# A hand-written order for the last two token groups, and other issue times for gathers and weight loads, in a transformer layer with routed experts

## The diff under test

Group 7's t2 steps, group 6's and 7's shared-expert steps and their routing steps are called in an order written out by hand. A down step is split into its matmuls (`dn_mm`) and its addition on VectorE (`dn_add`). One down projection of group 6 stands before the last router, two stand between the last group's choice steps and its count, and the fourth and the whole shared expert of group 7 stand after its scatters. The read of `meta` is placed directly behind the scatters. The first half of layer one waits for blocks 0 to 2 alone. A gather for expert e+2 is issued right after the transpose that frees its buffer. The weight loads of experts 1, 2 and 3 wait for gathers to have landed.

```diff
-            vec(lambda e: e.tensor_tensor(w2v, tp[:, :], sm[:, :], ALU.mult), k_id)
+            K["w12", g] = vec(lambda e: e.tensor_tensor(w2v, tp[:, :], sm[:, :], ALU.mult), k_id)
...
-                in_=ext[:, 2 * t:2 * t + 2], in_offset=None), K["pos", g], k_id, k_pad)
+                in_=ext[:, 2 * t:2 * t + 2], in_offset=None), K["pos", g],
+                K["w12", g], k_id, k_pad)
...
-    def b_steps(g):
+    def b_steps(g, apart=False):
+
...
-        def dn(t, i, h):
+        held = {}
+
+        def dn_mm(i, h):
...
-            k = p.op("tensor", f, [K["sgu", g, x] for x in range(4)], K["wdn"], w)
-            K["dn", g] = k
+            K["dn", g] = p.op("tensor", f, [K["sgu", g, x] for x in range(4)], K["wdn"], w)
+            held[i, h] = kb, bank, K["dn", g]
+
+        def dn_add(i, h):
+            kb, bank, k = held[i, h]
+            t = 2 * g + i
             x = xr[t % NX]
...
+        if apart:
+            for fn in (dn_mm, dn_add):
+                steps += [lambda i=i, h=h, fn=fn: fn(i, h) for i in range(2) for h in range(2)]
+            return steps
         for i in range(2):
             for h in range(2):
-                steps.append(lambda i=i, h=h: dn(2 * g + i, i, h))
+                steps.append(lambda i=i, h=h: (dn_mm(i, h), dn_add(i, h)))
...
-    merged(t2_steps(NG - 1), b_steps(NG - 2), r_steps(NG - 2))
+    (_, turn, bc0, bc1, bc2, bc3, om00, om01, ln2a0, om10, ln2b0, om11, ln2a1, tr20, ln2b1, rt0,
+     tr21, rt1) = t2_steps(NG - 1)
+    gu60, gu61, gu62, gu63, *dn6 = b_steps(NG - 2, True)
+    gu70, gu71, gu72, gu73, *dn7 = b_steps(NG - 1)
+    first6, choose6, choose26, weights6, weights26, count6, ranks6, places6, rows6, *sct6 = r_steps(NG - 2)
+    for f in (first6, choose6, gu60, choose26, turn, bc0, bc1, bc2, bc3, gu61, gu62, om00, om01,
+              weights6, count6, om10, ln2a0, om11, ln2b0, ln2a1, gu63, tr20, ln2b1, ranks6, rt0, tr21,
+              places6, dn6[0], rows6, weights26, dn6[4], rt1):
+        f()
+    for f in sct6:
+        f()
     end_2 = [p.now("tensor", "vector", "scalar"), K["x2o", NT - 1], K["x2o", NT - 2]]
-    ew_ready(1, end_2)
-    rl = r_steps(NG - 1)
-    bl = b_steps(NG - 1)
-    merged(rl[:9], bl[:4])
-    merged(rl[9:], bl[4:])
+    first7, choose7, choose27, weights7, weights27, count7, ranks7, places7, rows7, *sct7 = r_steps(NG - 1)
+    for f in (first7, choose7, choose27, dn6[1], dn6[2], weights7, count7, ranks7, places7, rows7,
+              weights27):
+        f()
+    for f in sct7:
+        f()
+    k_meta = p.dma("sync", s_meta, lambda e: e.dma_start(
+        out=meta[:, :].rearrange("p (b c) -> p b c", c=2), in_=metad[:, 0:EB * NE, :]), K["sct"])
     vecf = K["r"]
+    for f in (dn6[3], *dn6[5:], gu70, gu71, gu72, gu73, *dn7):
+        f()
...
-    k_meta = p.dma("sync", s_meta, lambda e: e.dma_start(
-        out=meta[:, :].rearrange("p (b c) -> p b c", c=2), in_=metad[:, 0:EB * NE, :]), K["sct"])
...
-        k = p.op("tensor", f, [K["xst", e_, i] for i in range(EB)], k_ew[e_, 0], w)
+        k = p.op("tensor", f, [K["xst", e_, i] for i in range(HC * c // 128, (HC * c + HC - 1) // 128 + 1)],
+                 k_ew[e_, 0], w)
...
     for i in range(EB):
         gather(0, i)
-    for i in range(EB):
+    ew_ready(1, end_2, K["xs", 0, EB - 1])
+    for i in range((EB + 1) // 2):
         flip(0, i)
         gather(1, i)
-    for q in (2, 3):
-        ew_ready(q, end_b)
+    ew_ready(2, end_b, K["xs", 1, (EB + 1) // 2 - 1])
...
                 l1(e_, c, f_)
                 m = 8 * c + f_
-                if e_ + 1 < NE and m % 3 == 2:
-                    flip(e_ + 1, m // 3)
+                if e_ == 0 and m in (1, 3):
+                    i = EB // 2 + (m + 1) // 2
+                    flip(0, i)
+                    gather(1, i)
+                    if i == EB - 1:
+                        ew_ready(3, K["xs", 1, i])
+                n = (m - 6) // 2 if e_ == 0 else m // 3
+                if e_ + 1 < NE and (m >= 6 and m % 2 == 1 if e_ == 0 else m % 3 == 2):
+                    flip(e_ + 1, n)
+                    if e_ + 2 < NE:
+                        gather(e_ + 2, n)
         for i in range(EB):
             l2(e_, i)
-            if e_ + 2 < NE:
-                gather(e_ + 2, i)
```

## The computation

```python
def _attn(x, wq, wk, wv, w1, w2, gn_scale, gn_bias):      # 16 heads of 64
    scores = einsum('bsnd,btnd->bnst', q, k) * D[None]    # D: decay, causal
    ret = einsum('bnst,btnd->bsnd', scores, v)
    norm = (ret - mean) / sqrt(var + 1e-05) * gn_scale + gn_bias
    gate = x @ w1
    return (gate * sigmoid(gate) + norm) @ w2

def _moe_forward(xf, router_w, w1, w2, shared_gate_up, shared_down, shared_gate_w):
    probs = softmax(xf @ router_w)
    topw, topi = top_k(probs, 2)
    combine = zeros((n, E)).at[arange(n)[:, None], topi].add(topw)
    h = silu(einsum('nd,edf->nef', xf, w1))               # D = F = 1024, E = 8
    routed = einsum('ne,ned->nd', combine, einsum('nef,efd->ned', h, w2))
    gate, up = split(xf @ shared_gate_up)
    shared = sigmoid(xf @ shared_gate_w) * (silu(gate) * up @ shared_down)
    return routed + shared

x = x + _attn(layernorm(x), ...)
x = x + _moe_forward(layernorm(x), ...)
```

## Baseline

| | us |
|---|---|
| median of 3 runs | 910.3 (906.92 to 912.39) |
| the profiled execution | 905.02 |
| its span, slowest core (core 7) | 903.5 |
| spans of the eight cores | 895.3 to 903.5 |
| TensorE matmul busy | 728.6 (81%) |
| VectorE busy | 319.7 (35%) |
| ScalarE busy | 291.0 (32%) |
| GpSimd busy | 248.1 (27%) |
| granted TensorE clock, mean | 0.908 |

### One profiled run, no edit

How to read it: one execution, slowest core, us unless ns; L and a number is a source line. 1 busy time by engine, 2 the same in 40 slices (tenths; PEclk the granted TensorE clock), 3 DMA queues, 4 the chain that set the end, 5 groups by cost and what they waited for, 6 DMA issues and landing times.

```text
span 903.5 us, 15436 instructions; the slowest of 8 cores (895.3 to 903.5 us)
## 1 busy us (share of the span) xinstructions
PE 728.6 (81%) x5736; PEld 476.1 (53%) x5736; DVE 319.7 (35%) x869; ACT 291.0 (32%) x489; POOL 248.1 (27%) x236
## 2 busy tenths in 40 slices
PE   3668798898888988979878616978879896999992
PEld 3435565666555655656545414554546453657551
DVE  4455465764665548636555401000000000001000
ACT  1543534235233352252302001332323231333431
POOL 2223204225043141250602121322313130532312
PEclk9968888999998999999989956998979898999997
DMA  8999999999999599496798695294949593935725
GB/s 188 224 180 174 153 108 152 136 100 158 122 142 135 71 140 121 69 135 76 111 139 176 231 300 189 48 249 98 244 103 237 126 236 106 175 57 119 112 33 92
DMA packets 44256, 130.21 MB, mean 144 GB/s; under 512 B 6784, under 2 KB 7168, under 8 KB 42320
## 3 DMA queue, kind: packets, MB, share of 16 engines
q0 software_dynamic: 32528, 75.56, 59.5%
q1 hardware_dynamic: 11200, 52.25, 20.4%
q10 hardware_dynamic: 448, 1.34, 0.6%
HBM read 138.16 MB, written 64.40 MB: 224 GB/s over the span
## 4 chain that ended last, share of the span: by engine, by line
PE 58%; DMA 15%; DVE 10%; issue 7%; POOL 5%; ACT 2%; DVEq 0%; ACTq 0%; POOLq 0%; SPq 0%
DMA xs<-x2rd,meta 12%; PE P L848 11%; PE P L1015 11%; PE P L996 11%; PE P L661 7%; PE P L465 6%; PE P L871 5%; POOL out L1026 3%; DVE u L646 2%; PE P L979 2%; DMA wv_st<-wvb 1%; DVE pb L514 1%; DVE gate L650 1%; POOL xs L968 1%; DVE stt L371 1%
## 5 line engine op out<-in xcount | busy, mean ns | idle before, releaser
L996 PE MATMUL P<-xst,ew 128*128 128x320 bf16 x1024 | 155.6, 311 | 1.0 <-DVE xst L983 1.0
L1015 PE MATMUL P<-ew,hT 128*128 128x512 bf16 x640 | 139.4, 379 | 0.0
L848 PE MATMUL P<-x2T,wgu_sb 128*128 128x256 bf16 x1024 | 127.3, 287 | 4.6 <-DVE pb L514 4.6
L983 DVE COPY xst<-P 128x1024 bf16<-128x1024 bf16 x40 | 27.7, 692 | 292.0 <-PE P L979 292.0
L1026 POOL DMA_INDIRECT out<-yb,meta x40 | 63.4, 1586 | 237.5 <-PE P L1015 170.8
L996 PEld LDWEIGHTS P<-xst,ew 128*128 128x128 bf16 x1024 | 102.6, 102 | 44.3 <-issue 1.3
L1002 ACT ACTIVATE hT<-P 128x320 bf16<-128x320 f32 x128 | 56.0, 437 | 186.9 <-PE P L996 186.9
L848 PEld LDWEIGHTS P<-x2T,wgu_sb 128*128 128x128 bf16 x1024 | 103.7, 103 | 22.9 <-issue 6.1
L1015 PEld LDWEIGHTS P<-ew,hT 128*128 128x128 bf16 x640 | 62.5, 98 | 74.3
L376 POOL TENSOR_TENSOR mv<-mv,mhalf 128x1 f32<-128x1 f32 x32 | 17.7, 554 | 276.6 <-DVE r L801 174.3
L1021 ACT ACTIVATE yb<-P,meta 128x512 f32<-128x512 f32 x80 | 55.0, 687 | 85.2 <-PE P L1015 85.2
(11 more groups left out here) (126 smaller groups left out, 839.7 us busy)
## 6 DMA issues: line engine op xcount, KB each, us to landing
wbd<-we POOLq DMA_DIRECT2D x56, 512.0 KB, 23.1
ew<-wbd SPq DMA_DIRECT2D x14, 2048.0 KB, 18.3
xr<-x SPq DMA_DIRECT2D x16, 512.0 KB, 16.3
out<-xr SPq DMA_DIRECT2D x16, 512.0 KB, 13.9
wgu_sb<-wgu POOLq DMA_DIRECT2D x1, 4096.0 KB, 60.0
x2rd<-x SPq DMA_DIRECT2D x16, 256.0 KB, 8.9
ew<-we POOLq DMA_DIRECT2D x4, 1024.0 KB, 27.8
w1a_sb<-w1a POOLq DMA_DIRECT2D x1, 2048.0 KB, 26.7
```

Of the source, the lines that this page charges most:

```text
L848: last = e.matmul(bank[:, GT * j:GT * j + GT], wgu[:, 2048 * k + a:2048 * k + a + 128], x2T[b][:, GT * k:GT * k + GT], start=(k == 0), sto ...
L996: last = e.matmul(bank[:, 0:HC], ew[e_ % 4][:, 1024 * k + 128 * f_:1024 * k + 128 * f_ + 128], xst[e_ % 2][:, CAP * k + HC * c:CAP * k + H ...
L1015: last = e.matmul(bank[:, :], hT[e_ % 2][:, CAP * k + 128 * i:CAP * k + 128 * i + 128], ew[e_ % 4][:, 8192 + 1024 * k + 512 * h:8192 + 102 ...
```

## On the chip

Run time went down by 7.2%.

The kernel takes 844.4 us (median of 4 runs, 840.84 to 847.27) for 909.5 us before (4 runs): a ratio of 0.928, 95% interval 0.923 to 0.933, 65 us saved. The profiled execution took 845.33 us, its span was 843.8 us on core 2, the slowest.

The account below looks back on a forecast made before the run. The prediction took a chain of routing work and transfers as the bound, TensorE waiting for gathered tokens. Saving 27 us up to the first expert matmul and 30 in the experts, 57 off 910, gave 853 us, 8 times in 10 within 833 to 880.

Parts of the forecast that it names:

- 30 of 42 us would go: In the eight experts: of 42 us of waits for late gathers and lower-clock matmuls behind them, 30 us were to be saved.
- 12 would stay: About 12 us of the experts' waits were to remain, mostly in experts 0 and 1, whose weight loads now start late.
- the 293 of eight undisturbed ones: Eight experts without waits, at 36.9 us each and the last without next transposes, were put at about 293 us, against 335.5.
- 38 us for 60: From the last router to the first expert matmul: forecast 38 us instead of 60.
- three gathers landing within about 10 us: Expert 0's gathers, no longer beside the weight loads of experts 1 to 3: three expected within about 10 us.
- The shared expert held back costs nothing: About 23 us of shared-expert matmuls, moved behind the last lists' count, were to fill idle TensorE time at no cost.
- The earlier last router: Three down projections of group 6 taken from in front of the last router were to save about 5 us.
- The sum of 57 us: Total forecast saving against 910 us: 27 us up to the first expert matmul and 30 us in the experts.
- The slower end: Weight loads, later and crossed by gathers, hold layer one some 8 us per expert, ending near 917 us; chance of slower 0.04.

## Review

### Why the prediction was right, and what in it was not

The main cause of the 65 us is the issue time of the gathers. Moving only them, right behind the transpose that frees their buffer, took the kernel before from a span of 899.2 to 864.2 us (medians over the cores); taking only them out of the changed kernel raised it from 844.4 to 880.1 us. Two smaller causes stand ahead of the experts: the hand-written order, 12.5 us of span when it alone was undone (5.4 when only the shared expert was mixed back into the lists), and the weight loads of experts 1 to 3 kept off the lists and first gathers: 11.6 us ahead of the experts, of which the experts give most back, so that 2.8 us of span remain. With 0.5 us for the start of layer one on three blocks, the parts undone one at a time come to 52 of the 61 us of span; how they cover each other was not measured.

**The waits inside the experts.** In the kernel before, GpSimd issued the gathers for expert e+2 in its program order between the additions of expert e's result blocks, and TensorE waited for them. The chain of waits of that kernel, core 7 (L1026 adds a result block into `out`, L979 transposes a gathered block):

```profile
585.11 1.60 POOL out L1026
...
588.54 1.59 POOL out L1026
...
590.39 21.50 DMA xs<-x2rd,meta
...
612.14 1.01 PE P L979 x8
```

I forecast that 30 of 42 us would go, since the gathers leave some 20 us earlier, and that 12 would stay because experts 0 and 1 would wait for late weights. The gathers do leave that much earlier: on core 0 the third one for expert 2 is issued 17.9 us after expert 0's first layer-one matmul, 36.7 before. The experts fell from 332.6 to 307.4 us, so 25 went and 14 stay over the 293 of eight undisturbed ones. The size is about right, the reason for the rest is not, so that it came out near 12 is luck. The early gathers alone bring 294.9 us: they take away all of the waits.

What stays is mostly due to the late weight loads, and not as a wait for weights: no matmul waited for them. They lie over the accumulations of expert 0, which land in 33.5 us (median of five on core 0) for 6.9 with the loads issued early, where the experts took 299.6 us; ScalarE waits 16.8 us for a result buffer (core 2), and TensorE 10.2 us for ScalarE. On that core 16.2 us stay: 12.2 in expert 1, which are the 10.2 and matmuls at a lower clock behind them (granted clock 0.60 from 573 to 578 us), and 3.9 in expert 0, whose first matmuls also run at a lower clock (0.63 from 515 to 525 us) and which transposes two of its own blocks.

**From the last router to expert 0.** I forecast 38 us for 60, by three gathers landing within about 10 us; it was 34.2 for 59.5. On core 2 the third gather, the last that layer one asks for, landed 10.8 us after the first was issued, 8.3 us after its own issue; the fifth, for which layer one had to wait before, took 24.2. That the weight loads were in the way is shown: issuing them early again costs 11.6 us in this stretch. But in the new order they hit the scatters of the lists (13.6 us to landing, 2.5 where they are held back) and not the gathers, which landed in 6.4 us even so. Starting layer one on three blocks, which I counted in, is worth 3.6 us here and 0.5 us of span.

**The shared expert held back costs nothing.** I forecast that its matmuls, moved behind the lists, fill time in which TensorE was idle anyway. Right in the main: mixing them into the lists again lengthened the span by 5.4 us. But on core 0 they end at 508.0 us, when the first three gathers are in, and TensorE goes straight on to the transposes. On five of the eight cores it waits for none of these gathers: there the held matmuls, and not the gathers, now set when layer one starts. On core 0 that is about a microsecond, an estimate from the third gather's issue at 502.9 us and the median landing of 3.8 us of the first three.

**The earlier last router** is the term that was mis-sized: 5 us for three down projections taken out, 12.7 measured. I priced only the down projections that were moved behind the router. In the kernel before, a gate/up step, which I had not counted, and one of the down projections stood between the four output projections of the last group. Its chain of waits, core 7 (L661 output projection, L848 gate/up, L871 down projection):

```profile
465.42 6.03 PE P L661 x16
471.48 3.51 PE P L848 x32
474.99 1.73 PE P L661 x8
476.71 1.73 PE P L871 x8
478.44 1.73 PE P L661 x8
480.17 1.74 PE P L871 x8
```

From the start of the first output projection to the end of the last: 14.8 us (465.4 to 480.2) before, 6.9 us after (462.4 to 469.3, core 2), where gate/up comes behind all four. Of these 7.9 us, 3.5 are the gate/up step and 1.7 the down projection. The other 2.6 are the first two output projections, which took 6.0 us where they now take 3.4: TensorE had stood idle for 6.0 us ahead of them, and its granted clock was 0.62, mostly the lower of its two levels (1.2 GHz); in the changed kernel it had been idle for 2.3 us, and the clock was 1.00, the higher level (2.4 GHz). Before on core 7, then after on core 2 (stretch, its length, TensorE busy, granted clock, DMA share, GB/s):

```profile
465.00:472.00 7.00, 6.58 (x25) 0.62 1.01 130
```

```profile
462.00:466.00 4.00, 3.57 (x19) 1.00 1.00 107
```

The first output projection also starts 3.0 us earlier on these two cores, which I have not traced further. The even mixture put back alone returns 11.4 us of the 12.7. The sum of 57 us was 8 short, mostly by this term (7.7 too little), with 3 too little for the stretch behind the router and 5 too much for the experts.

**The slower end**, weight loads running behind in every expert, which I gave 0.04, did not come. The median load did rise, from 18.3 us (430 to 780 us) to 24.0 us (430 to 720 us), but from expert 4 on a load is issued three experts ahead of its use, and beyond expert 1 the experts follow each other at 36.9 us.

### What to carry to other kernels

Issue a transfer where its buffer comes free, not where the loop has a convenient place: on an in-order queue the gathers stood behind result blocks they had nothing to do with. When a large load is postponed to spare a short transfer, look up which other short transfers it will then lie over. And when work is taken from in front of a critical step, count all that stands between the step's own pieces in the engine's order, not only what is moved past its end, and look at the granted clock that its first piece gets after an idle time.

### What the runs showed of the hardware

While weight loads and indirect transfers were in flight together (515 to 575 us, core 0 of the changed kernel), the two queues moved nearly the same number of packets, 986 and 983, but 14.5 MB and 3.3 MB, at 75.3% and 24.2% of the engines' time. On the other cores they differ more, at most 929 and 1124 on core 6. The transfers with small packets got a fifth of the bytes and their landing went from 6.9 to 33.5 us. The Trainium skill says, in DMA: Bandwidth & Descriptors, section "Queues, rings and completion order", that each engine takes turns between the queues it has work for, a whole packet at a time; the equal counts agree with that. Whether the packets that the profile counts are the packets of that rule, no run here shows.

It was not expected that even a scatter of a few bytes pays for it: 13.6 us beside a weight load for 2.5. Here, too, the counts are equal: 166 packets each, with 2.24 MB of weights and 0.01 MB of lists (DMA queues, 495 to 508 us, core 0 with the loads issued early):

```profile
q1 hardware_dynamic: 166, 2.24, 72.6%
q0 software_dynamic: 166, 0.01, 1.0%
```
